# A two-layer retention network on one core: the second norm's normalisation on ScalarE

**Profile.** How to read it: one execution, slowest core, us unless ns; L and a number is a source line. 1 busy time by engine, 2 the same in 40 slices (tenths; PEclk the granted TensorE clock), 3 DMA queues, 4 the chain that set the end, 5 groups by cost and what they waited for, 6 DMA issues and landing times.

```text
span 791.7 us, 34924 instructions
## 1 busy us (share of the span) xinstructions
PE 739.6 (93%) x15040; PEld 622.4 (79%) x15040; DVE 592.8 (75%) x2068; ACT 496.4 (63%) x1138; POOL 331.9 (42%) x390
## 2 busy tenths in 40 slices
PE   5999999999999999999999999999999999999973
PEld 3878878888878888888887888888888778888862
DVE  5566677787867868787776878777787887769656
ACT  3477666667766667766566676665677666676710
POOL 6422235263353426335452533534353443535441
PEclk9599999999999999999999999999999999999995
DMA  4000000000000101001000011000000010100000
GB/s 165 3 29 2 4 3 3 3 22 11 29 2 3 30 3 30 2 3 29 3 30 3 2 29 30 3 4 29 3 29 3 3 30 2 29 4 15 2 16 26
DMA packets 19481, 13.35 MB, mean 17 GB/s; under 512 B 768, under 2 KB 18560, under 8 KB 19328
## 3 DMA queue, kind: packets, MB, share of 16 engines
q1 hardware_dynamic: 17600, 9.54, 4.0%
q10 hardware_dynamic: 1728, 1.59, 0.6%
HBM read 6.93 MB, written 4.19 MB: 14 GB/s over the span
## 4 chain that ended last, share of the span: by engine, by line
PE 78%; ACT 10%; DVE 5%; issue 5%; DMA 1%; POOL 0%; DVEq 0%; ACTq 0%; POOLq 0%
PE F L462 15%; PE R L417 14%; PE RET L450 6%; ACT z_h L540 5%; PE F L297 5%; PE R L301 5%; PE RET L441 4%; PE R L305 4%; PE F L305 4%; PE F L298 3%; PE F L301 3%; DVE z_l L737 3%; PE R L297 3%; PE R L298 3%; ACT hid L623 3%
## 5 line engine op out<-in xcount | busy, mean ns | idle before, releaser
L1047 POOL TENSOR_TENSOR rs<-vv,power 128x4 f32<-128x4 f32 (+1 forms) x144 | 125.4, 892 | 380.6 <-DVE vv L708 336.1
L869 DVE TENSOR_TENSOR S<-R,con 128x768 f32<-128x768 f32 x128 | 116.6, 952 | 70.2 <-PE R L417 69.8
L608 ACT COPY vx<-vt 32x128 f32<-32x128 f32 x512 | 150.7, 294 | 7.2 <-DVE hbias L749 1.6
L417 PEld LDWEIGHTS R<-q_in,kx 32*128 32x128 f32 x4096 | 126.9, 190 | 31.1 <-issue 25.2
L417 PE MATMUL R<-q_in,kx 32*128 32x64 f32 (+1 forms) x4096 | 136.7, 276 | 4.1 <-DVE S L869 1.9
L462 PE MATMUL F<-w,hid 128*128 128x128 f32 x1024 | 122.8, 278 | 2.5 <-ACT hid L623 1.7
L462 PEld LDWEIGHTS F<-w,hid 128*128 128x128 f32 x1024 | 116.7, 192 | 5.0 <-ACT hid L623 3.9
L623 ACT ACTIVATE hid<-F,f1bias 128x512 f32<-128x512 f32 x128 | 82.5, 683 | 28.5 <-PE F L301 28.4
L1043 POOL TENSOR_TENSOR X<-X,row 128x512 f32<-128x512 f32 x64 | 81.7, 1277 | 23.0 <-DVE Z L702 23.0
L540 ACT ACTIVATE z_h<-F 128x512 fp32r<-128x512 f32 x64 | 37.9, 593 | 77.8 <-PE F L305 77.8
L297 PE MATMUL F<-z_h,w_h 128*128 128x512 f32 x128 | 57.3, 448 | 13.6 <-ACT z_h L540 12.7
(11 more groups left out here) (112 smaller groups left out, 1399.6 us busy)
## 6 DMA issues: line engine op xcount, KB each, us to landing
xin<-x_dram SPq DMA_DIRECT2D x16, 256.0 KB, 4.0
out_dram<-OUT SPq DMA_DIRECT2D x16, 256.0 KB, 2.8
w<-ffn_w_dram ACTq DMA_DIRECT2D x2, 512.0 KB, 7.2
wp<-proj_w_dram ACTq DMA_DIRECT2D x1, 512.0 KB, 4.9
row<-rows_dram SPq DMA_DIRECT2D x1, 512.0 KB, 9.1
con<-consts_dram SPq DMA_DIRECT2D x1, 418.0 KB, 5.1
wo_in<-reto_w_dram SPq DMA_DIRECT2D x1, 128.0 KB, 5.9
ws_in<-sign_w_dram SPq DMA_DIRECT2D x1, 64.0 KB, 6.9
```

Source lines behind the costliest of these rows:

```text
L417: mm = nc.tensor.matmul(R[g][:, at:at + w], kx[quad(g), t * CHUNKS + c, :, :], q_in[quad(g), t, c * CHUNK:c * CHUNK + w], start=True, stop ...
L608: ins = nc.scalar.copy(vx[j * CHUNK:(j + 1) * CHUNK, :, c, :, j * DH:(j + 1) * DH], v[:, :, :, j, :])
L869: nc.vector.tensor_tensor(S[t][:, :, :].rearrange("p g (h n) -> p g h n", h=HALVES), RB[:, :, at:at + S_TILE].rearrange("p g (h n) -> p g ...
L1047: nc.gpsimd.tensor_tensor(dst, src, power[:, 0:dst.shape[1]], ALU.pow).then_inc(done, 1)
```

**Starting point.**

| | before |
|---|---|
| median of 3 runs | 791.59 us (791.39 to 792.61) |
| the profiled execution, its own time | 793.46 us |
| span of the profiled execution | 791.7 us |
| busy: TensorE (PE) | 739.6 us, 93% |
| busy: VectorE (DVE) | 592.8 us, 75% |
| busy: ScalarE (ACT) | 496.4 us, 63% |
| busy: GpSimd (POOL) | 331.9 us, 42% |
| VectorE's four normalisations (L702) of one turn | 1.13 us |
| "issue" in the chain just before a turn's first scores | 0.13 to 0.17 us |
| chain that ended last | PE 78%, ACT 10%, DVE 5%, issue 5% |

**Task.**

```python
ln_x = layer_norm(x, ln1_g[i], ln1_b[i])
q, k, v, xo = split(ln_x @ proj_w[i] + proj_b[i])      # 16 heads of 8
scores = einsum('bhld,bhmd->bhlm', q, k) * D            # D: decay, causal
ret = einsum('bhlm,bhmd->bhld', scores, v) * silu(xo)
x = x + ret @ reto_w[i] + reto_b[i]
h = layer_norm(x, ln2_g[i], ln2_b[i])                   # the second norm
x = x + gelu(h @ ffn1_w[i] + ffn1_b[i]) @ ffn2_w[i] + ffn2_b[i]
```

**Patch.** ScalarE writes `Z2` as `X * rs2 + nm2`, tile by tile, with a scale and a bias per token. VectorE makes `minus2`, the negated mean, and GpSimd `nm2 = minus2 * rs2`, for two tiles at a time. ScalarE does this behind the evictions of projections 1 and 2 and ahead of `last_transposed` and `values`. VectorE no longer normalises.

```diff
@@ ScalarE
-            def scaled(dst, src, part):
-                for t in range(TILES):
+            def scaled(dst, src, nm, rs, tiles=range(TILES)):
+                for t in tiles:
                     ins = nc.scalar.activation(dst[:, t, :], src[:, t, :], IDENTITY,
-                                               bias=nm1[:, part, t:t + 1], scale=rs1[:, part, t:t + 1])
+                                               bias=nm[:, t:t + 1], scale=rs[:, t:t + 1])
                 return ins
...
+                def second_normalise():
+                    for h in range(TILES // PAIR):
+                        act.wait_ge(nm2_ok, f.count(2, h + 1))
+                        if h == 0 and f.past():
+                            act.wait_ge(z2_t, f.count(1, 0))
+                        scaled(Z2, X[f.stream], nm2, rs2, range(h * PAIR, (h + 1) * PAIR)).then_inc(z2_ok, 1)
...
                     projection(r, 1)
                     projection(r, 2)
+                if has_f:
+                    second_normalise()
                 if tail is not None:
                     last_transposed()
@@ VectorE
                 def second_norm():
 
+                    if f.past():
+                        dve.wait_ge(nm2_ok, f.count(2, 0))
...
+                    opposite(minus2[:, 0:PAIR], mv2[:, 0:PAIR, :])
                     shifted(vv2[:, 0:PAIR], mv2[:, 0:PAIR, :]).then_inc(ln2, 1)
...
+                    opposite(minus2[:, PAIR:], mv2[:, PAIR:, :])
                     shifted(vv2[:, PAIR:], mv2[:, PAIR:, :]).then_inc(ln2, 1)
-
-                def second_normalise():
-                    if f.past():
-                        dve.wait_ge(z2_t, f.count(1, 0))
-                    for h in range(TILES // PAIR):
-                        dve.wait_ge(rs2_ok, f.count(2, h + 1))
-                        normalise(Z2, X[fst], mv2, rs2, range(h * PAIR, (h + 1) * PAIR)).then_inc(z2_ok, 1)
...
                 if has_r:
                     keys(0)
-                if has_f:
-                    second_normalise()
@@ GpSimd
                     for h in range(TILES // PAIR):
                         pair = slice(h * PAIR, (h + 1) * PAIR)
+                        if h == 0 and f.past():
+                            pool.wait_ge(z2_ok, f.count(2, 0))
                         inverse_root(rs2[:, pair], vv2[:, pair], ln2, f.count(6, 4 + 2 * h), rs2_ok)
+                        pool.wait_ge(rs2_ok, f.count(2, h + 1))
+                        nc.gpsimd.tensor_tensor(nm2[:, pair], minus2[:, pair], rs2[:, pair],
+                                                ALU.mult).then_inc(nm2_ok, 1)
```

More of the change, by code:

```diff
@@ L148, in retention_ffn @@
         vv1, rs1, nm1 = (sb(n, [P, 2, TILES]) for n in ("vv1", "rs1", "nm1"))
-        minus1 = sb("minus1", [P, TILES])
+        minus1, minus2, nm2 = (sb(n, [P, TILES]) for n in ("minus1", "minus2", "nm2"))
         vv2, vv3, vv4, rs2, rs3, rs4 = (sb(n, [P, TILES]) for n in ("vv2", "vv3", "vv4", "rs2", "rs3", "rs4"))
@@ L186, in retention_ffn @@
         prep_pool = sem("prep_pool")
-        rs0_ok, nm0_ok, nm1_ok = sem("rs0_ok"), sem("nm0_ok"), sem("nm1_ok")
+        rs0_ok, nm0_ok, nm1_ok, nm2_ok = sem("rs0_ok"), sem("nm0_ok"), sem("nm1_ok"), sem("nm2_ok")
         rs1_ok, rs2_ok, rs3_ok, rs4_ok = (sem(f"rs{n}_ok") for n in range(1, 5))
@@ L551, in first_normalise @@
                     act.wait_ge(z1_t, r.count(1, 0))
-                scaled(Z1, X[r.stream] if r.layer else xin[r.stream], 0).then_inc(z1_ok, 1)
+                scaled(Z1, X[r.stream] if r.layer else xin[r.stream], nm1[:, 0, :], rs1[:, 0, :]).then_inc(z1_ok, 1)
             def input_normalise(r):
@@ L556, in input_normalise @@
                     act.wait_ge(nm0_ok, r.group(1, 1))
-                    scaled(X[r.stream], xin[r.stream], X0_PART).then_inc(x0_ok, 1)
+                    scaled(X[r.stream], xin[r.stream], nm1[:, X0_PART, :], rs1[:, X0_PART, :]).then_inc(x0_ok, 1)
             def z1_high(r):
@@ L710, in opposite @@
             def opposite(dst, mv):
-                nc.vector.tensor_scalar(dst[:, :], mv[:, :, 0], -1.0, None, ALU.mult)
+                nc.vector.tensor_scalar(dst, mv[:, :, 0], -1.0, None, ALU.mult)
             def first_norm(r):
@@ L722, in first_norm @@
                     statistics(xin[st], st1, mv1, ln1, lambda k: r.count(4, k))
-                    opposite(minus1, mv1)
+                    opposite(minus1[:, :], mv1)
                     shifted(vv1[:, X0_PART, :], mv1)
```

**Predicted.** The prediction took TensorE to bound the kernel (93% busy, 78% of the chain of waits). 18 turns at 1.0 us, 13 at 2.5 and one last at about 1 gave 51 us more, so 842 us, likely between 828 and 857.

**Effect.** New time over old: 1.095, so slower.

The changed kernel takes 868.81 us, the median of 4 runs (867.1 to 869.59), against 791.49 us before (790.78 to 792.61): the ratio is 1.095, 95% interval 1.0921 to 1.0978. It is 77 us slower.

What follows compares the result with a forecast made beforehand.

Steps and rivals of the forecast that it cites:

- TensorE bounds, and a late operand moves the whole turn: Whole kernel: TensorE, 93% busy and 78% of the chain, runs in order, so an operand late early in a turn moves it.
- A turn without a tail: 1.0 us more, for 18 turns: Second norm: roots, biases and activations on ScalarE bring its high part and the waiting matmul 1.0 us later, 18 turns.
- A turn with a tail: 2.5 us more, for 13 turns: TensorE's last product: ScalarE copies the transposed last norm only after the activations, so it starts about 2.5 us later, 13 turns.
- if waits of 2.5 us lowered TensorE's clock it would be more: TensorE's clock after waits of 2.5 us: if lowered, the time would exceed 842 us; no size given.
- Nothing later in a turn gives it back: Rest of a turn after the delayed operands: nothing there has slack to give the 1.0 or 2.5 us back.
- One last turn at about 1 us: End of the kernel: one last turn, without a next one, costs about 1 us more.
- The chance of slower: Whole kernel: chance 0.96 that the changed kernel is slower by over 0.2%.

**Why the prediction was wrong.**

The main cause of the slowdown is the place of the activations in ScalarE's queue in the 14 turns with a tail. ScalarE first normalises `Z2`, for which it must wait for GpSimd, and only then copies the transposed last norm, which TensorE's last product needs. With only these two exchanged on ScalarE the kernel took 823.95 us against 793.6 (ratio 1.040 in place of 1.095): 43 of the 77 us.

**TensorE bounds, and a late operand moves the whole turn.** Right. TensorE's time without work rose by 51 us of the 76 us of span.

**A turn without a tail: 1.0 us more, for 18 turns.** Right, but for one turn (below): 0.9 us by the mean of nine such turns. The prediction counted root, bias and activations one behind the other, and the copy of the values came 2.73 us after the start of the first root where it had about 2.65. More than half of this isn't the move to ScalarE. With the normalisation left on VectorE and only negations and biases added, such a turn took 0.5 us more than before and the kernel 816.7 us against 793.6: 23 us, of which about 14 went when GpSimd made both biases behind both roots (803.3 against 793.9). With the activations on ScalarE, and there behind the copy of the last norm, it took 823.95 us: ScalarE in VectorE's place costs 7 to 8 us on top. What both biases behind both roots would give back with the activations on ScalarE was not run. The Trainium skill, "Trainium Architecture — The Big Picture", section "The five engines, in one table", has VectorE per element up to about three times as fast as ScalarE in simple arithmetic; here a 128x128 tile took 345 ns on VectorE and 485 ns on ScalarE, 1.4 times.

**A turn with a tail: 2.5 us more, for 13 turns.** This is the term that failed. The wait itself was right: TensorE waits 2.6 us for the copy in each of the 13. But the turn grew by 4.0 us (23.41 to 27.38) in the ten with a fall of the clock and by 3.3 to 3.8 us in the three without; over the 13 it is 50 us in place of 32.5, 18 us more. Three things came on top:
- The last product starts from a standstill: in the chain of waits it takes 1.16 us at full clock, in place of 0.89.
- In ten turns the clock went to its lower level behind the wait. In one of them the last product took 1.67 us and the three passes of projection 3 in the chain 0.43 us each, nearly twice the 0.23 to 0.25 of before. The prediction named this ("if waits of 2.5 us lowered TensorE's clock it would be more") and gave it no time and no chance.
- Where it stayed up, VectorE's third key expansion ran beside GpSimd's output addition and took 1.45 to 1.48 us in place of 0.48 to 0.78, and TensorE waited 0.84 to 0.86 us before the scores. The prediction did not have this.

The last two largely stand in for each other, which is why the turns without a fall (26.8 to 27.5 us) were nearly as long as those with one. When ten extra matmuls filled the wait, so that the clock no longer fell in these turns nor in the one at 296 us, the kernel took 862.7 us, 6 us less and not the 20 us that the lower clock costs in matmul time (an estimate: half of the 41 us spent at half speed). When GpSimd's addition was put behind VectorE's work as well, it took 852.5 us, another 10 us less. What remains of the order's cost is 28 us. By turn lengths 2.0 us of it are in each of the 13 turns (26.2 us against 24.3 with the copy first), 25 us in all. That this is the wait itself with its standing start is argued: no run takes the two apart.

**Nothing later in a turn gives it back.** Right, but the question that was missing is what the shift brings together. Before the change the output addition began when the key expansion was almost done and ran beside VectorE's next operation, the decayed queries, which the scores don't need and which took 1.56 us in place of 0.68:

```profile
442.20 1.33 POOL L1102 TENSOR_TENSOR OUT<-YC,U 128x512 f32<-128x512 f32 x1
442.52 1.56 DVE L818 TENSOR_TENSOR qd<-q_in,con 128x512 f32<-128x512 f32 x1
```

Behind the 2.6 us wait, at full clock, the addition began 0.1 us before the key expansion instead of 0.6 us after its start.

**One turn without a tail.** The turn from 290.5 us took 27.91 us, 5.0 us over before: the clock was at its lower level for most of 296 to 304 us. This is 4 us that no term had. The last wait of 2.6 us was 29 us back, and TensorE's waits just ahead were 0.4 to 0.6 us, so what brought this fall is not shown. With the wait in the turns with a tail filled, and also with the copy first, the clock stayed up here and the turn took 24.4 and 25.1 us.

**One last turn at about 1 us.** This failed too. Its last product waited 4.6 us for the copy, against 0.7 before, and the clock was at its lower level for more of the end. The last two turns took 60.0 us in place of 53.1, 7 us more where the prediction had about 2; with the copy first they took 57.0 us.

**The sum and the range.** 842 us, 828 to 857, against 868.8. The chance of slower was right. The range was made for the waits alone: turns with a tail gave 18 us more than their term, the single turn without a tail 4 us and the end 5 us; the start, 3 us quicker, took some of it back. The lower clock was named without a time, and the meeting of addition and key expansion was not in the sum at all.

**What to carry to other kernels.**

An operation put into an in-order queue can delay everything behind it by its work and by its wait: read what else waits in that queue in each kind of turn, and put what is already ready ahead of what is not. A small multiply on GpSimd between two roots is in the chain of all tiles behind it, although it takes 0.2 us. A wait of TensorE isn't priced by its length alone: add what the clock loses behind it, and look at which operations of the other engines the shift lays side by side, as those may turn up in its place when the clock is cured.

**What the runs showed of the hardware.**

- In one execution of the changed kernel, after waits of equal length, 2.6 us, TensorE's granted clock stayed at 2.4 GHz in three turns with a tail and went to 1.2 GHz in the ten later ones. Once more (296 to 304 us) it fell behind waits of only 0.4 to 0.6 us, for about twice as long. With the wait filled by ten 128x512 matmuls (2.54 us of work, 0.30 us of wait left) it never fell in these turns.
- VectorE's 128x512 tensor-scalar from SBUF to SBUF takes 0.48 us alone and 1.46 to 1.48 us when GpSimd's 1.29 us addition starts just before it; with the addition started later, the expansion is 0.48 us, and the addition, now beginning beside the decayed queries (0.68 us), takes 1.56 us. The Trainium skill, "SBUF — State Buffer", section "Who interferes with whom", says that such an operation in a 2-port mode and a GpSimd instruction lock each other out of a shared pair of ports, the first to issue keeping it for its whole length; the trace of the run with the filled wait agrees in the order: the expansion, begun at 372.34 us, 0.11 us after the addition, ends at 373.80 us, behind the addition's end at 373.52 us. It ends only 0.28 us behind it, less than the 0.48 us that it takes alone, so a lock for the whole length is not shown by these records. Which mode the expansion ran in, no run here shows.
